# Graph network, last layer: rows turned on TensorE and multiplied with all sixteen weight blocks, harmonics applied by VectorE behind the multiplication

## The chip, the cores and the metric

One core of a Trainium2 chip runs the whole program. The metric is the device time of one execution in microseconds (us); lower is better.

## The reference

Four graph layers follow one another on 100,000 nodes with 32 features and 25,000 edges; after each comes a residual and a layer norm over the 32 features. The edges are sorted by destination. The change touches the last layer only:

```python
def _L3_gnn_ref(node_features, edge_vectors, edge_index, W, b):
    sources, targets = (edge_index[0], edge_index[1])
    Y = real_sh_l3(edge_vectors)                       # 16 harmonics per edge
    msg = node_features[sources][:, :, None] * Y[:, None, :]
    agg = jax.ops.segment_sum(msg, targets, num_segments=n_atoms)
    out = agg.reshape(n_atoms, -1) @ W + b             # W: (32 features * 16 harmonics, 32)
    return out
...
x = _layernorm(x + _L3_gnn_ref(x, edge_attr_3, edge_index, L3_gnn_W, L3_gnn_b), axis=-1)
```

For one edge with source row f (32 values) and harmonics Y (16 values) the message is the sum over k of Y[k] times (f times W's block k), 32 values. Messages of one destination are summed; the sum can come after the multiplication, as both are linear.

## The kernel before

The 25,000 edges are padded to 49 groups of 512 (`NG` = 49), each group four chunks of 128 edges (`GC` = 4). A layer is a software pipeline over the groups. Every engine runs its own program, written by `steps(engine, [(stage, lag), ...])`: in step t the engine works on group t - lag of each stage, in the order in which the list names them, and it does not start step t + 1 before step t is through. Stages put together in one inner tuple on VectorE are woven: their instructions alternate, the first ones of all stages going out in the order of the list. Engines wait for each other by semaphores whose counts are named in `tick`, `need` and `wait_ge`. `tick` on TensorE skips counts of zero and below.

In the last layer the stages before the change are, by engine:

- GpSimd (POOL): `fetch("l3")`, lag 0, four indirect DMAs that gather the group's source rows into `row` (L595, four slots, s = g mod 4; it waits until VectorE has spread the group that last held the slot); `put("l3")`, lag 8, four indirect DMAs that write finished rows from `wide` to `out` (L609). A small copy (L555) takes a window of indices every fourth group for each of the two.
- VectorE (DVE), woven: `unfan3` lag 2, `scan_sum` lag 4, `variance` lag 7, `invert` lag 8, `spread3` lag 0. `spread3` multiplies the row by the 16 harmonics (L1850, 2,048 values per partition, the tile `spread` in `early`) and turns the result in 32 by 32 blocks (L1854, into `fan` in `late`). `scan_sum` is the running segment sum over 512 edges (L1691). `variance` (L1712) and `invert` (L1720) belong to the layer norm.
- TensorE (PE): `turn_sums` lag 5, `turn_msg` lag 3, `project3` lag 1. `project3` runs sixteen matmuls with 128 rows and 128 columns of weights (L924), `w3_d` being the weights block-diagonally; `turn_msg` (L889) turns messages so that the scan can run along the edges; `turn_sums` (L806, L809, L811) turns the sums back, with the residual and bias, into a z bank.
- ScalarE (ACT): `scale_out` lag 8 (L1133), `deviation` lag 7 (L1122), `move_z` lag 6 (L1114, L1115), which reads the z bank.

The z bank of a layer is set by

```python
z_bank = lambda tag, s: psum[7] if tag == "l1" else psum[7 * (s % 2)]
```

so the last layer has two, PSUM banks 0 and 7, and `turn_sums` of group g waits (L802) until ScalarE has read the z of group g - 2. Layer 1 has one z bank and waits for the z of group g - 1. The order of layer 1 on TensorE is `weights1` 0, `radial1` 1, `turn_msg` 2, `turn_sums` 4, and on VectorE `scan_sum` 3, `variance` 6, `invert` 7, `couple1` 1; `couple1` multiplies radial weights out of PSUM with couplings in SBUF (L1781, L1787) and sums them (L1793, L1794, L1797).

Of the kernel before, what the change touches and what calls it, by code (L numbers as in the profile page):

```python
# [9 lines left out]
ALU = mybir.AluOpType  # L10
ACT = mybir.ActivationFunctionType
AX = mybir.AxisListType.X

P = 128
F = 32
# [3 lines left out]
GC = 4  # L19
# [164 lines left out]
def steps(eng, stages, n=NG, start=0, stop=None, unroll=UNROLL):  # L184

    stages = [s if isinstance(s[0], tuple) else (s,) for s in stages]  # L190
    deep = max(lag for together in stages for _, lag in together)
    rounds = unroll // UNROLL
    first = -(-(deep + 4) // unroll) * unroll
    last = n // unroll * unroll

    def step(t, at):
        for together in stages:
            running = []
            for stage, lag in together:
                if isinstance(t, int):  # L200
                    g = t - lag
                    if 0 <= g < n:
# [12 lines left out]
    for t in range(start, first if looped else stop):
        step(t, 0)
    if looped:
        with eng.Fori(first // unroll, last // unroll) as i:
            for at in range(unroll):
                step(i, at)  # L220
        for t in range(last, stop):
            step(t, 0)

def build(nc, x, src, dst, attr, weight, w0, fcw, fcb, bias0, w1, b1, w2, b2, wq, wk, wv, wout, w3, b3, out):
    ctx = ExitStack()
    with ctx:
# [131 lines left out]
        msg = sb("msg", [P, FEW, GC, F])  # L359
        ends = msg  # L360

        spread = def_[:, 0:16 * GC * F]
        fan = late[:, 0:2 * 16 * GC * F].rearrange("p (t e) -> p t e", t=2)
        w3_d = zs_flat.rearrange("p (k m) -> p k m", k=16)

        *base_f, bof, bmf, brf, short_x = carve(kept_g[:, :, :].rearrange("p c k -> p (c k)"),
                                                (2 * BJ * F,) * 3 + (2 * BJ * 2 * F, 24 * BJ, 8 * BJ, BL * F))
# [30 lines left out]
        norm0 = sqrt(4.0 * pi) / sqrt(16.0)  # L398
        norm1 = sqrt(4.0 * pi) * sqrt(3.0) / sqrt(32.0)

        z_bank = lambda tag, s: psum[7] if tag == "l1" else psum[7 * (s % 2)]

        block = ctx.enter_context(nc.Block())

# [1 line left out]
        def _(sp):  # L406
# [123 lines left out]

            steps(sp, [(put_rows, 0), (flags("l2", flag_row(cont_d[1]), "l2_scanned"), 0), (results("l2", 1), 10)])
            release("l2", "l2_scanned")
            sp.wait_ge(S("diagonal_zero"), 1)
            for q in range(4):
                sp.dma_start(w3_d[q * F:(q + 1) * F, :, q * F:(q + 1) * F], w3.rearrange("(f k) o -> f k o", k=16))\
                  .then_inc(S("w3_in"), 16)
            steps(sp, [(flags("l3", flag_row(cont_d[1]), "l3_scanned"), 0)])

        @block.gpsimd
        def _(pool):  # L540
# [40 lines left out]
            def fetch(tag, sources, free, down=False):  # L581

                def load(g, s, k, turn):
                    for name in free:
                        hold(S(name), g - FEW + 1)
                    if tag in ("l0", "geo", "l1", "l2"):
                        hold(rows_kept.sem(s), rows_kept.after(tag, s, k))
                    if s == 0:
                        window("win", phases.index(tag), win[:, turn], [rows for _, rows, _ in sources], g, k, down)
                    slot = FEW - 1 - s if down else s  # L590
                    for j, (tab, _, col) in enumerate(sources):
                        for c in range(GC):
                            wdt = tab.shape[1]
                            dest = row[:, s, c, col:col + wdt]
                            pool.indirect_dma_start(dest, None, tab, bass.IndirectOffsetOnAxis(win[:, turn, j, slot, c:c + 1], 0))\  # L595
                                .then_inc(rows_in.sem(s), 16)
                return load
# [53 lines left out]
            for b in range(2):  # L651
# [7 lines left out]
            settled("l0")  # L659
            results_out("l2")  # L660
            pool.wait_ge(S("rows_ready"), 1)
            steps(pool, [(fetch("l3", [(states, get_3, 0)], ["l3_spread"]), 0),
                         (put("l3", put_o, lambda s, c: wide[:, s, c, 0:F]), 8)], unroll=2 * UNROLL)
            settled("l3")

# [37 lines left out]
        def _(pe):  # L703
# [94 lines left out]
            def turn_sums(tag):  # L798

                def f(g, s, k):  # L800
                    tick(S(f"{tag}_scanned"), g + 1)
                    tick(S(f"{tag}_zread"), g if tag == "l1" else g - 1)  # L802
                    if tag == "l1":
                        tick(rows_kept.sem(s), rows_kept.after(tag, s, k + 1))
                    z = z_bank(tag, s)[:, 0:GC * F]
                    pe.matmul(z.rearrange("p (c f) -> p c f", c=GC), (ident2 if tag == "l2" else ident)[:, :],  # L806
                              kept[:, bass.ds(g * GC, GC), F:2 * F], start=True, stop=False)
                    if tag == "l3":
                        pe.matmul(z, ones[:, :], bias4[:, 1, :, :].rearrange("p c f -> p (c f)"), start=False, stop=False)  # L809
                    for c in range(GC):  # L810
                        last = pe.matmul(z[:, c * F:(c + 1) * F], agg[:, s, c * P:(c + 1) * P], centring[:, :],  # L811
                                         start=False, stop=(c == GC - 1))
                    last.then_inc(S(f"{tag}_z"), 1)
                return f
# [102 lines left out]

            def project3(g, s, k):

                tick(S("l3_fanned"), g + 1)  # L920
                tick(S("l3_unfanned"), g - 1)
                v3 = fan[:, s % 2, :].rearrange("p (c k e) -> p k c e", c=GC, k=16)
                for q in range(16):
                    last = pe.matmul(psum[1 + s % 2][:, 0:P].rearrange("p (c e) -> p c e", c=GC), w3_d[:, q, :], v3[:, q, :, :],  # L924
                                     start=(q == 0), stop=(q == 15))
                last.then_inc(S("l3_projected"), 1)

            pe.wait_ge(S("w3_in"), 64)
            steps(pe, [(turn_sums("l3"), 5), (turn_msg("l3", "l3_unfanned"), 3), (project3, 1)])

        @block.scalar
        def _(act):
# [105 lines left out]
            act.activation(mix2[:, :], psum[3][:, 0:F], ACT.Copy, scale=1.0 / HEADS).then_inc(S("att_made"), 1)  # L1038

            def move_rows(tag, width, after, lag):
                def f(g, s, k):
                    act.wait_ge(S(f"{tag}_turned"), g + 1)
                    need(act, S(after), g - FEW + 1)
                    act.copy(xt[0:width, s, :], psum[0][0:width, :]).then_inc(S(f"{tag}_xt"), 1)
                return f

# [11 lines left out]
            def base_next(g, s, k):  # L1059
# [1 line left out]

            base = [(base_next, 0), (later(base_store), 3), (later(base_square("base2_step", 2, BASE2_LINKS, "base_squares4")), 2),
                    (later(base_square("base1_step", 3, BASE1_LINKS, "base_squares")), 1), (later(base_radii4), 2), (later(base_radii), 1)]
            scores0 = [(move_rows("l0", 2 * F, "l0_sps", 0), 0), (move_score("l0", 5, 0, False), 1)]
            steps(act, base, n=BT - AHEAD, stop=SCORE_AT - AHEAD)
            for t in range(SCORE_AT, BT + 3):
                steps(act, base, n=BT - AHEAD, start=t - AHEAD, stop=t - AHEAD + 1)
# [100 lines left out]
            softmax_moves(1)  # L1168
            steps(act, [(scale_out("l2"), 7), (deviation("l2"), 6), (move_z("l2"), 5), (move_weighted("l2"), 0)])

            steps(act, [(scale_out("l3"), 8), (deviation("l3"), 7), (move_z("l3"), 6)])

        @block.vector
        def _(dve):
# [663 lines left out]
            steps(dve, [((scan_sum("l2", lambda s: psum[3 + s]), 3), (variance("l2"), 6), (invert("l2"), 7)), (weigh("l2", 1, slice(0, F)), 0)])  # L1838

            dve.wait_ge(S("l2_msg"), NG)
            dve.wait_ge(S("l2_done"), NG)
            v.memset(w3_d[:, :, :], 0.0).then_inc(S("diagonal_zero"), 1)

            def spread3(g, s, k):

                chain = Chain(dve, S("l3_spread"), g)
                dve.wait_ge(rows_in.sem(s), rows_in.after("l3", s, k + 1))
                need(dve, S("l3_fanned"), g)
                yield chain(v.tensor_tensor(spread.rearrange("p (c q f) -> p c q f", c=GC, q=16),  # L1850
                                            row[:, s, :, 0:F].unsqueeze(2).to_broadcast([P, GC, 16, F]),
                                            kept_g[:, bass.ds(g * GC, GC), AT_HAR:AT_HAR + 16].unsqueeze(3).to_broadcast([P, GC, 16, F]), ALU.mult))
                need(dve, S("l3_projected"), g - 1)
                v.transpose(fan[:, s % 2, :], spread).then_inc(S("l3_fanned"), 1)  # L1854

            def unfan3(g, s, k):

                dve.wait_ge(S("l3_projected"), g + 1)
                need(dve, S("l3_msg"), g - FEW + 1)
                v.transpose(msg[:, s, :, :].rearrange("p c f -> p (c f)"), psum[1 + s % 2][:, 0:P]).then_inc(S("l3_unfanned"), 1)  # L1860
                yield from ()

            steps(dve, [((unfan3, 2), (scan_sum("l3", lambda s: psum[5 + s % 2]), 4), (variance("l3"), 7), (invert("l3"), 8), (spread3, 0))])

# [17 lines left out]
```

## Time and profile before

| | |
|---|---|
| three runs | 3086.01, 3089.93, 3094.05 us (median 3089.93) |
| the profiled execution | 3085.84 us, span 3084.0 us |
| busy over the span | DVE 72%, POOL 68%, PE 56%, PEld 43%, ACT 16% |
| last layer, first gather to end | about 2464 to 3084 us |

### The profile page before, as it was taken

The page shows a single profiled execution, that of the slowest core. Times are in us where ns is not written, and L with a number is a line of the kernel's source. Part 1 is how long each engine was busy: PE and PEld are TensorE (multiplying, and loading weights), DVE is VectorE, ACT ScalarE, POOL GpSimd, SP SyncE. Part 2 cuts the span into 40 slices and gives each one's busy share as a digit, 9 for nine tenths or more (in the row PEclk, how much of TensorE's full clock was granted, in tenths as well). Part 3 has the DMA queues.
Part 4 walks back from the last instruction along what each step waited for, and adds up shares of the span by engine and source line. Part 5 has one row for each costly group of instructions (what it writes and reads, how often), then busy time and mean ns, then how long its engine had stood idle before and what let it go on. Part 6 is the DMA issues. An engine that isn't in the chain of part 4 may idle for free.

```text
span 3084.0 us, 36036 instructions
## 1 busy us (share of the span) xinstructions
PE 1720.2 (56%) x7305; PEld 1335.1 (43%) x7305; DVE 2206.8 (72%) x4861; ACT 503.2 (16%) x1758; POOL 2092.6 (68%) x2109
## 2 busy tenths in 40 slices
PE   0001110244418888688888886555388666666663
PEld 0000000144415555466666664444255465665653
DVE  6599978988878888799999996555643365445442
ACT  0001100222211111122222221000243301111111
POOL 7777777577646662676666662777577777777776
PEclk9999995555555555555555555555675587777776
DMA  8712221577613332111111111222122200000000
GB/s 63 72 45 57 50 48 24 141 165 164 159 43 65 76 77 65 34 26 26 26 25 25 25 26 23 38 38 36 25 47 47 52 15 14 16 15 15 15 16 11
DMA packets 408370, 150.47 MB, mean 49 GB/s; under 512 B 326006, under 2 KB 382217, under 8 KB 408296
## 3 DMA queue, kind: packets, MB, share of 16 engines
q1 hardware_dynamic: 301024, 67.19, 10.6%
q0 software_dynamic: 62720, 39.11, 8.0%
q10 hardware_dynamic: 44552, 43.40, 6.5%
q14 instruction: 54, 0.44, 0.0%
q8 instruction: 20, 0.33, 0.0%
HBM read 67.42 MB, written 66.20 MB: 43 GB/s over the span
## 4 chain that ended last, share of the span: by engine, by line
DVE 41%; issue 27%; POOL 19%; PE 4%; DMA 4%; ACT 2%; DVEq 1%; another core or an unknown queue 1%; POOLq 1%; ACTq 0%; SPq 0%
POOL row L595 11%; POOL out L609 7%; DVE late L1787 5%; DVE early L1427 3%; DVE msg L1797 3%; DVE early L1428 2%; DVE early L1691 2%; DMA row<-states,win 2%; DVE early L1850 2%; DVE late L1770 2%; DVE msg L1794 1%; PE bank L781 1%; DMA row<-edge_x,win 1%; DVE early L1319 1%
## 5 line engine op out<-in xcount | busy, mean ns | idle before, releaser
L595 POOL DMA_INDIRECT row<-states,win x784 | 780.9, 996 | 319.7 <-issue 219.5
L627 POOL DMA_INDIRECT row<-in_x,win x392 | 393.4, 1004 | 126.2 <-issue 115.2
L924 PE MATMUL bank<-late,zs 128*128 128x128 f32 x1568 | 275.1, 357 | 219.1 <-DVE msg L1860 192.9
L924 PEld LDWEIGHTS bank<-late,zs 128*128 128x128 f32 x1568 | 267.7, 270 | 230.3 <-issue 230.3
L1691 DVE TENSOR_TENSOR_SCAN early<-flag,early,bank 32x512 f32<-32x512 f32 x192 | 241.1, 1256 | 149.2 <-DMA flag<-cont_d 70.3
L609 POOL DMA_INDIRECT out<-early,win_p x196 | 261.3, 1333 | 74.1 <-issue 57.8
L1850 DVE TENSOR_TENSOR early<-row,kept_g 128x2048 f32<-128x2048 f32 x49 | 112.5, 2296 | 271.5 <-DMA row<-states,win 271.5
L713 PE MATMUL bank<-ident,early 128*128 128x128 f32 x116 | 38.5, 445 | 433.1 <-DVEq L1441 373.9
L595 POOL DMA_INDIRECT row<-res_g,win x196 | 209.1, 1067 | 91.1 <-issue 50.6
L595 POOL DMA_INDIRECT row<-edge_x,win x196 | 208.7, 1065 | 91.1 <-issue 51.5
L609 POOL DMA_INDIRECT out<-row,win_p x196 | 204.6, 1044 | 89.8 <-issue 57.2
L811 PE MATMUL bank<-centring,early 32*128 32x32 f32 x1176 | 215.9, 333 | 0.0
L713 PEld LDWEIGHTS bank<-ident,early 128*128 128x128 f32 x116 | 17.4, 205 | 453.5 <-DVEq L1441 330.8
L811 PEld LDWEIGHTS bank<-centring,early 32*128 32x128 f32 x1176 | 203.3, 256 | 19.8 <-issue 17.2
L1787 DVE TENSOR_TENSOR late<-bank,late 128x768 f32<-128x768 f32 x196 | 178.1, 950 | 10.1 <-DVE late L1787 9.8
L880 PE MATMUL bank<-w2r,zs 65*128 65x256 f32 x392 | 178.6, 636 | 1.5 <-DVEq L1796 1.5
L761 PE MATMUL bank<-ident,row 128*64 128x128 f32 x196 | 50.7, 414 | 215.8 <-DMA row<-edge_x,win 138.8
L781 PE MATMUL bank<-zs,mix 128*32 128x512 f32 x196 | 161.4, 921 | 4.6 <-ACT zs L1101 4.6
L1133 ACT ACTIVATE kept<-cent,rad 128x32 f32 (+1 forms) x392 | 93.8, 310 | 357.1 <-DVE rad L1720 357.1
L771 PEld LDWEIGHTS bank<-ident,xw 128*128 128x128 f32 x392 | 64.4, 202 | 201.3 <-issue 201.3
L806 PE MATMUL bank<-kept,ident 128*128 (+1 forms) x294 | 87.2, 390 | 105.5 <-ACT sqr L1115 105.4
L880 PEld LDWEIGHTS bank<-w2r,zs 65*128 65x128 f32 x392 | 125.2, 335 | 29.8 <-issue 3.9
(368 smaller groups left out, 3865.9 us busy)
## 6 DMA issues: line engine op xcount, KB each, us to landing
flag<-cont_d SPq DMA_DIRECT2D x196, 64.0 KB
states<-early SPq DMA_DIRECT2D x49, 256.0 KB, 2.4
row<-states,win POOLq DMA_INDIRECT x784
kept_g<-in_x ACTq DMA_DIRECT2D x39, 320.0 KB, 3.8
states<-kept_g ACTq DMA_DIRECT2D x39, 320.0 KB, 4.1
out<-kept_g ACTq DMA_DIRECT2D x39, 320.0 KB, 4.6
row<-in_x,win POOLq DMA_INDIRECT x392
edge_x<-row SPq DMA_DIRECT2D x49, 128.0 KB, 2.6
```

The lines of the kernel that those rows point to most:

```text
L595: pool.indirect_dma_start(dest, None, tab, bass.IndirectOffsetOnAxis(win[:, turn, j, slot, c:c + 1], 0))\
L609: pool.indirect_dma_start(out, bass.IndirectOffsetOnAxis(win_p[:, turn, s, c:c + 1], 0), of(s, c), None, bounds_check=N - 1, oob_is_err=Fa ...
L627: pool.indirect_dma_start(row[:, s, c, j * F:(j + 1) * F], None, x, bass.IndirectOffsetOnAxis(win[:, turn, j, s, c:c + 1], 0))\
L781: pe.matmul(psum[3 + s][0:F, :], mix[:, :], zs[:, s, :], start=True, stop=True)\
L811: last = pe.matmul(z[:, c * F:(c + 1) * F], agg[:, s, c * P:(c + 1) * P], centring[:, :], start=False, stop=(c == GC - 1))
L880: last = pe.matmul(psum[1 + pair][:, c * 256:(c + 1) * 256], hid[:, s, at:at + P], w2r[:, 0:256], start=True, stop=True)
L924: last = pe.matmul(psum[1 + s % 2][:, 0:P].rearrange("p (c e) -> p c e", c=GC), w3_d[:, q, :], v3[:, q, :, :], start=(q == 0), stop=(q == 15))
L1133: last = act.activation(to, cent[:, s, c, :], ACT.Copy, scale=rad[:, s, 1, c:c + 1])
L1427: v.tensor_tensor(o[:, :, 0, :], i[:, :, 0, :], i[:, :, 1, :], ALU.min)
L1691: v.tensor_tensor_scan(agg[:, s, :], flag[:, s, :], bank(s)[0:F, :], 0.0 if first else agg[:, (s - 1) % FEW, GE - 1:GE], ALU.mult, ALU.add)\
L1787: last = v.tensor_tensor(prod1[:, c, :, :, :], rad1.unsqueeze(2).to_broadcast([P, 8, 3, F]), cpl1[:, b, c, :, :].unsqueeze(1).to_broadcast ...
L1850: yield chain(v.tensor_tensor(spread.rearrange("p (c q f) -> p c q f", c=GC, q=16), row[:, s, :, 0:F].unsqueeze(2).to_broadcast([P, GC, 16 ...
```

## The change

VectorE no longer prepares the operand. TensorE turns the gathered rows (`turn_rows`, lag 0, out to PSUM bank 0), ScalarE moves them to `xt` (`move_rows`, lag 0), and `project3` (lag 1) multiplies each chunk's 32 by 128 turned rows with all sixteen weight blocks at once, 512 columns, into PSUM banks 1 to 4. VectorE's `couple3` (lag 1) multiplies these by the harmonics and sums over the sixteen, in two pairs of chunks. The z bank of the last layer becomes bank 7 alone, as bank 0 now holds the turned rows, and `turn_sums` waits for the z of the group just ahead. The lags behind the projection shrink by one; `put` stays at 8. The weights are loaded by one DMA instead of four, after the weighed values of layer 2 are out of `zs`, and laid out anew by one ScalarE copy; the clearing of `w3_d` is gone.

```diff
@@ -398,7 +397,7 @@
-        z_bank = lambda tag, s: psum[7] if tag == "l1" else psum[7 * (s % 2)]
+        z_bank = lambda tag, s: psum[7] if tag in ("l1", "l3") else psum[7 * (s % 2)]
@@ -530,10 +529,8 @@
-            sp.wait_ge(S("diagonal_zero"), 1)
-            for q in range(4):
-                sp.dma_start(w3_d[q * F:(q + 1) * F, :, q * F:(q + 1) * F], w3.rearrange("(f k) o -> f k o", k=16))\
-                  .then_inc(S("w3_in"), 16)
+            sp.wait_ge(S("l2_msg"), NG)
+            sp.dma_start(w3_rows.rearrange("f (k o) -> f k o", k=16), w3.rearrange("(f k) o -> f k o", k=16)).then_inc(S("w3_in"), 16)
@@ -659,7 +656,7 @@
-            steps(pool, [(fetch("l3", [(states, get_3, 0)], ["l3_spread"]), 0),
+            steps(pool, [(fetch("l3", [(states, get_3, 0)], ["l3_turned"]), 0),
                          (put("l3", put_o, lambda s, c: wide[:, s, c, 0:F]), 8)], unroll=2 * UNROLL)
@@ -799,7 +796,7 @@
-                    tick(S(f"{tag}_zread"), g if tag == "l1" else g - 1)
+                    tick(S(f"{tag}_zread"), g if tag in ("l1", "l3") else g - 1)
@@ -917,16 +914,16 @@
             def project3(g, s, k):
 
-                tick(S("l3_fanned"), g + 1)
-                tick(S("l3_unfanned"), g - 1)
-                v3 = fan[:, s % 2, :].rearrange("p (c k e) -> p k c e", c=GC, k=16)
-                for q in range(16):
-                    last = pe.matmul(psum[1 + s % 2][:, 0:P].rearrange("p (c e) -> p c e", c=GC), w3_d[:, q, :], v3[:, q, :, :],
-                                     start=(q == 0), stop=(q == 15))
-                last.then_inc(S("l3_projected"), 1)
-
-            pe.wait_ge(S("w3_in"), 64)
-            steps(pe, [(turn_sums("l3"), 5), (turn_msg("l3", "l3_unfanned"), 3), (project3, 1)])
+                tick(S("l3_xt"), g + 1)
+                for c in range(GC):
+                    if c % 2 == 0:
+                        tick(S("l3_multiplied"), g * 2 + (c // 2 - 1))
+                    last = pe.matmul(psum[1 + c][:, :], xt[0:F, s, c * P:(c + 1) * P], w3_cols, start=True, stop=True)
+                    if c % 2:
+                        last.then_inc(S("l3_projected"), 1)
+
+            pe.wait_ge(S("w3_made"), 1)
+            steps(pe, [(turn_rows("l3", F), 0), (turn_sums("l3"), 4), (turn_msg("l3", "l3_coupled"), 2), (project3, 1)])
@@ -1168,7 +1165,9 @@
-            steps(act, [(scale_out("l3"), 8), (deviation("l3"), 7), (move_z("l3"), 6)])
+            act.wait_ge(S("w3_in"), 16)
+            act.copy(w3_cols.rearrange("f (o k) -> f o k", k=16), w3_rows.rearrange("f (k o) -> f o k", k=16)).then_inc(S("w3_made"), 1)
+            steps(act, [(move_rows("l3", F, "l3_projected", 2), 0), (scale_out("l3"), 7), (deviation("l3"), 6), (move_z("l3"), 5)])
@@ -1838,29 +1837,24 @@
-            dve.wait_ge(S("l2_msg"), NG)
+            def couple3(g, s, k):
+
+                chain = Chain(dve, S("l3_couple_step"), g * 3)
+                need(dve, S("l3_msg"), g - FEW + 1)
+                for pair in range(2):
+                    dve.wait_ge(S("l3_projected"), g * 2 + (pair + 1))
+                    for c in range(2):
+                        last = v.tensor_tensor(prod3[:, pair, c, :, :], psum[1 + 2 * pair + c][:, :].rearrange("p (o k) -> p o k", k=16),
+                                               kept_g[:, bass.ds(g * GC + (2 * pair + c), 1), AT_HAR:AT_HAR + 16].to_broadcast([P, F, 16]),
+                                               ALU.mult)
+                    yield chain(last)
+                    dve.sem_inc(S("l3_multiplied"), 1)
+                    last = v.tensor_reduce(msg[:, s, 2 * pair:2 * pair + 2, :], prod3[:, pair, :, :, :], AX, ALU.add)
+                yield chain(last)
+                dve.sem_inc(S("l3_coupled"), 1)
...
-            steps(dve, [((unfan3, 2), (scan_sum("l3", lambda s: psum[5 + s % 2]), 4), (variance("l3"), 7), (invert("l3"), 8), (spread3, 0))])
+            steps(dve, [((scan_sum("l3", lambda s: psum[5 + s % 2]), 3), (variance("l3"), 6), (invert("l3"), 7), (couple3, 1))])
```

TensorE, one full step of the last layer's pipeline ahead of its loop. Before (the semaphores waited for are in brackets):

```order
L806 MATMUL bank<-kept,ident 128x128 [waits s_l3_scanned,s_l3_zread]
L809 MATMUL bank<-bias,ones 128x128
L811 MATMUL bank<-centring,early 128x32 x4
L889 MATMUL bank<-ident,msg 32x128 [waits s_l3_unfanned,s_l3_scanned]
L889 MATMUL bank<-ident,msg 32x128 x3
L924 MATMUL bank<-late,zs 128x128 [waits s_l3_fanned,s_l3_unfanned]
L924 MATMUL bank<-late,zs 128x128 x15
```

The same place of the changed program (L758 is `turn_rows`, L803 to L808 `turn_sums`, L886 `turn_msg`, L921 `project3`):

```order
L758 MATMUL bank<-ident,row 32x128 [waits s_rows_in1,s_l3_xt]
L758 MATMUL bank<-ident,row 32x128 x3
L803 MATMUL bank<-kept,ident 128x128 [waits s_l3_scanned,s_l3_zread]
L806 MATMUL bank<-bias,ones 128x128
L808 MATMUL bank<-centring,early 128x32 x4
L886 MATMUL bank<-ident,msg 32x128 [waits s_l3_coupled,s_l3_scanned]
L886 MATMUL bank<-ident,msg 32x128 x3
L921 MATMUL bank<-zs,xt 128x512 [waits s_l3_xt,s_l3_multiplied]
L921 MATMUL bank<-zs,xt 128x512
L921 MATMUL bank<-zs,xt 128x512 [waits s_l3_multiplied]
L921 MATMUL bank<-zs,xt 128x512
```

`project3` stays last in the step; it is now behind `turn_sums`, whose wait for `s_l3_zread` names the group just ahead, and behind `turn_msg`, whose wait is now for VectorE's sum.

VectorE, one step in the last layer's loop of the changed program (L1690 scan, L1711 variance, L1719 reciprocal, L1847 the products, L1852 the sums over sixteen):

```order
L1690 SCALAR_TENSOR_TENSOR early<-flag,early,bank 32x512 [waits s_l3_scanned,s_l3_z]
L1710 REGISTER_ALU
L1711 TENSOR_REDUCE sums<-sqr 128x4 [waits s_l3_zread]
L1719 RECIPROCAL rad<-rad 128x4 [waits s_l3_rad]
L132 ISA
L1845 ISA [waits s_l3_msg]
L1847 ISA [waits s_l3_projected]
L1847 TENSOR_TENSOR early<-bank,kept_g 128x512
```

In this place the program before had the scan, variance and reciprocal between `unfan3` and `spread3`, and `spread3` waited for the gathered rows; now the last stage of the step waits for TensorE's `project3` of the same step.

## Rows read from the trace of the kernel before

**Rows 1.** Sums by stretch, last layer: us; PE, PEld, DVE, ACT, POOL busy; clock; DMA.

```profile
2470.00:3036.00 566.00, 365.80 (x2302) 346.22 (x2302) 299.62 (x279) 62.59 (x299) 436.58 (x382) 0.78 0.07 15
```

**Rows 2.** Timeline of GpSimd, last layer: start us, us, instruction, idle before.

```profile
2529.95 1.01 POOL L609 DMA_INDIRECT out<-early,win_p  x1 [0.92 <-POOL win_p L555]
...
2651.77 2.97 POOL L609 DMA_INDIRECT out<-early,win_p  x1 [0.30 <-issue]
...
2657.62 0.99 POOL L595 DMA_INDIRECT row<-states,win  x1 [0.30 <-issue]
...
2662.69 1.02 POOL L609 DMA_INDIRECT out<-early,win_p  x1 [0.30 <-issue]
...
3023.15 1.02 POOL L609 DMA_INDIRECT out<-early,win_p  x1 [0.93 <-POOL win_p L555]
...
3039.04 0.98 POOL L609 DMA_INDIRECT out<-early,win_p  x1 [2.05 <-ACT early L1133]
```

**Rows 3.** Timeline of VectorE, last layer: first group, one in the middle, last group.

```profile
2471.17 2.29 DVE L1850 TENSOR_TENSOR early<-row,kept_g 128x2048 f32<-128x2048 f32 x1 [13.95 <-DMA row<-states,win]
...
2651.58 2.29 DVE L1850 TENSOR_TENSOR early<-row,kept_g 128x2048 f32<-128x2048 f32 x1 [4.68 <-DMA row<-states,win]
...
3035.45 0.32 DVE L1860 STREAM_TRANSPOSE msg<-bank 128x128 f32<-128x128 f32 x1 [5.17 <-PE bank L924]
...
3037.02 0.15 DVE L1720 RECIPROCAL rad<-rad 128x4 f32<-128x4 f32 x1
```

**Rows 4.** Timeline of VectorE, layer 1: one step's products, sums and norm.

```profile
1501.87 0.69 DVE L1781 TENSOR_TENSOR late<-bank,late 128x512 f32<-128x512 f32 x1 [0.19 <-DVE late L1777]
1502.48 1.81 DVE L1787 TENSOR_TENSOR late<-bank,late 128x768 f32<-128x768 f32 x2
...
1506.25 1.74 DVE L1793 TENSOR_REDUCE msg<-late 128x48 f32<-128x1536 f32 x1
1507.90 0.68 DVE L1794 TENSOR_REDUCE msg<-late 128x32 f32<-128x512 f32 x1
...
1510.62 1.27 DVE L1691 TENSOR_TENSOR_SCAN early<-flag,early,bank 32x512 f32<-32x512 f32 x1 [0.38 <-DVE msg L1797]
1511.82 0.25 DVE L1712 TENSOR_REDUCE sums<-sqr 128x4 f32<-128x128 f32 x1
1512.00 0.16 DVE L1720 RECIPROCAL rad<-rad 128x4 f32<-128x4 f32 x1
```

**Rows 5.** Timeline of GpSimd, layer 1, during the same products.

```profile
1503.02 0.95 POOL L595 DMA_INDIRECT row<-states,win  x1 [0.30 <-issue]
```

**Rows 6.** Timeline of TensorE, layer 1: what follows that step's norm.

```profile
1514.32 0.79 PE L806 MATMUL bank<-kept,ident 128*128 x2 [2.00 <-ACT sqr L1115]
1515.04 1.91 PE L811 MATMUL bank<-centring,early 32*128 32x32 f32 x8
1516.88 1.97 PE L864 MATMUL bank<-ident,wcol 128*64 128x128 f32 x8
```

**Rows 7.** Timeline of TensorE in layer 0, layer 2's query stage, layer 2's value stage.

```profile
1041.50 0.79 PE L792 MATMUL bank<-bias,ones 1*128 1x128 f32 x2
1042.09 1.75 PE L794 MATMUL bank<-ident,early 32*128 32x32 f32 x8
...
2054.33 1.01 PE L901 MATMUL bank<-ident,msg 128*32 128x128 f32 x4 [1.99 <-DVE msg L1807]
2055.28 2.07 PE L909 MATMUL bank<-mqk,early 32*128 32x128 f32 x8
...
2374.10 1.04 PE L781 MATMUL bank<-zs,mix 128*32 128x512 f32 x2
...
2380.44 1.92 PE L781 MATMUL bank<-zs,mix 128*32 128x512 f32 x2
```

**Rows 8.** Sums by stretch: layer 1, then layer 2's query stage.

```profile
1400.00:1600.00 200.00, 168.40 (x594) 135.67 (x594) 185.48 (x306) 40.82 (x166) 127.45 (x133) 0.50 0.14 25
...
2000.00:2150.00 150.00, 87.50 (x350) 64.14 (x350) 82.99 (x117) 0.00 (x0) 111.06 (x124) 0.50 0.21 38
```

More of the change, by code:

```diff
@@ L360, in build @@
         ends = msg
-        spread = def_[:, 0:16 * GC * F]
-        fan = late[:, 0:2 * 16 * GC * F].rearrange("p (t e) -> p t e", t=2)
-        w3_d = zs_flat.rearrange("p (k m) -> p k m", k=16)
+        prod3 = def_.rearrange("p (s c o k) -> p s c o k", s=2, c=2, o=F)
+        w3_rows, w3_cols = (zs_flat[0:F, n * 16 * F:(n + 1) * 16 * F] for n in range(2))
         *base_f, bof, bmf, brf, short_x = carve(kept_g[:, :, :].rearrange("p c k -> p (c k)"),
@@ L1038, in _, with move_rows @@
             act.activation(mix2[:, :], psum[3][:, 0:F], ACT.Copy, scale=1.0 / HEADS).then_inc(S("att_made"), 1)
-            def move_rows(tag, width, after, lag):
+            def move_rows(tag, width, after, each):
                 def f(g, s, k):
                     act.wait_ge(S(f"{tag}_turned"), g + 1)
-                    need(act, S(after), g - FEW + 1)
+                    need(act, S(after), each * (g - FEW + 1))
                     act.copy(xt[0:width, s, :], psum[0][0:width, :]).then_inc(S(f"{tag}_xt"), 1)
@@ L1063, in _ @@
                     (later(base_square("base1_step", 3, BASE1_LINKS, "base_squares")), 1), (later(base_radii4), 2), (later(base_radii), 1)]
-            scores0 = [(move_rows("l0", 2 * F, "l0_sps", 0), 0), (move_score("l0", 5, 0, False), 1)]
+            scores0 = [(move_rows("l0", 2 * F, "l0_sps", 1), 0), (move_score("l0", 5, 0, False), 1)]
             steps(act, base, n=BT - AHEAD, stop=SCORE_AT - AHEAD)
@@ L1838, in _ @@
             steps(dve, [((scan_sum("l2", lambda s: psum[3 + s]), 3), (variance("l2"), 6), (invert("l2"), 7)), (weigh("l2", 1, slice(0, F)), 0)])
-            dve.wait_ge(S("l2_msg"), NG)
-            dve.wait_ge(S("l2_done"), NG)
[L1843 to L1861, printed above, removed]
-            steps(dve, [((unfan3, 2), (scan_sum("l3", lambda s: psum[5 + s % 2]), 4), (variance("l3"), 7), (invert("l3"), 8), (spread3, 0))])
+            def couple3(g, s, k):
[12 more added lines that the diff above has]
+                dve.sem_inc(S("l3_coupled"), 1)
```

## The prediction

> **What bounds the kernel now.** Three views were read. The sums by stretch come first, to see which engine has no room in the last layer: GpSimd is busy 437 of 566 us, TensorE 366, VectorE 300 [rows 1]. The timeline of GpSimd says more than its share: ahead of nearly every indirect DMA stand 0.30 us of issue and no wait for another engine [rows 2], so GpSimd is full and the last layer runs at its pace. Its first finished rows go out at 2529.95 and those of the fortieth group after at 3023.15: 493.2 us for 40 steps, 12.33 us a step. In a step stand four fetches (2657.62 to 2662.69, 5.07 us) and four puts. One of the puts takes 2.97 us instead of 1.02. It starts 0.19 us into VectorE's 2.29 us product of two SBUF operands and ends 0.87 us after it [rows 2, 3]. About 2 us of a step are therefore a product on VectorE holding up GpSimd.
>
> The timelines of VectorE and TensorE in layer 1 are read last, since that layer already has the changed form: products out of PSUM, sums on VectorE, one z bank, and a wait for the z just ahead.
>
> **What the change removes.** The 2.29 us product and the turn behind it go, and with them what held GpSimd up. In layer 1 a DMA that starts amid a product of PSUM with SBUF takes 0.95 us, undisturbed [rows 4, 5]; the new products have such operands. GpSimd's own step would be 5.07 for the fetches, the same with 0.03 more a DMA for the puts (5.2), and about 0.4 for the two index copies in every four steps (0.92 us ahead of L609 instead of 0.30, and the copy itself): 10.6 us. That is worth having only if nothing else needs more than 10.6. The clearing of the weight tile and three of four weight loads go as well; they cost nothing before, as VectorE then idled 13.95 us until the first gathered rows landed at 2471.17 [rows 3], and the new load and copy have the same cover.
>
> **What it adds, at the lower clock.** `project3` is now four plain fp32 matmuls of 512 columns, eight instructions. A pair of such took 1.92 us in the value stage of layer 2 at the lower clock and 1.04 at the higher one [rows 7]. The 0.88 us between the two is half of what follows the clock, so at 1.2 GHz a pair has 1.7 to 1.76 us of columns and 0.16 to 0.2 behind them. I take 0.853 an instruction (1,024 cycles) and 0.21: 8 times 0.853 is 6.83, 7.04 to the end of the last. At 2.4 GHz it is 3.4 and 0.2. `turn_sums` has 0.72 for the residual (L806 to L811), 0.59 for the bias (L792 to L794) and 1.84 for the four sums (L811 to L864), 3.15 us [rows 6, 7]. `turn_msg` and `turn_rows` are each a turn of four blocks like L901: 0.95 us to the next start [rows 7]. TensorE alone thus needs 0.95 + 3.15 + 0.95 + 6.83 = 11.9 us a step.
>
> The contraction has only 32 rows, so most of the array stands idle under it. The query stage, with weights of 32 rows and turns of 32 columns, is the nearest stage in form, and its clock is 0.50 at 58% busy; layer 1, with 65-row weights as its largest part, is at 0.50 at 84% busy. The last layer before had 128 by 128 weights and 0.78 [rows 1, 8]. I take 0.50.
>
> The Trainium skill (TensorE: Matmul & The Clock Gate, Part 1) says that the throttled state is the default and that sustained activity releases it; by that a fuller TensorE would be given 2.4 GHz. Layer 1's row disagrees for such shapes, and what the other outcome would give is the second rival below.
>
> **What it chains.** This decides. In step t TensorE does `turn_rows` t, `turn_sums` t-4, `turn_msg` t-2, `project3` t-1. `turn_sums` t-4 waits for the z of t-5. ScalarE reads that z in its step t, behind `scale_out` t-7 and `deviation` t-6, which wait for VectorE's reciprocal and variance of step t. VectorE starts step t when `couple3` t-2 is through, and that is fed by `project3` t-2, the last thing TensorE did in step t-1. So nothing but `turn_rows` can overlap; each step is one round over three engines. Queued behind TensorE's wait are `turn_msg` and `project3`, for which VectorE waits. In layer 1 the same wait stands, 2.00 us [rows 6], but there the projection comes ahead of `turn_sums`, and VectorE has work meanwhile.
>
> The round, from the last column of `project3`:
>
> - VectorE: 0.04 to start; two products, 0.61 to the second (L1781 to the next start) and 0.69, 1.30; 0.19 until an instruction that waits for them starts (ahead of L1781); a sum of 1,024 values, between 0.68 (512) and 1.74 (1,536), in proportion 1.21; 0.38 to the scan; 1.20, 0.18 and 0.16 for scan, variance and reciprocal [rows 4]. Together 4.66.
> - ScalarE and the way to TensorE: reciprocal's end 1512.16 to L806 at 1514.32, 2.16 [rows 4, 6]. The same four instruction kinds stand between.
> - TensorE: 3.15 + 0.95 + 7.04 = 11.14.
>
> Sum 17.96, say 18.0 us a step, against 12.33.
>
> **The sum.** Row 0 is in at 2471.2. The first steps lack parts of the round. Projection 0 needs row 1 fetched (about 2477 with GpSimd undisturbed) and one turn: its end 2485. Projections 1 and 2 each follow VectorE's 2.8, one turn and 7.04, 10.9 us: 2507. The next two have `turn_sums` in TensorE's order but no wait for the norm, and part of its 3.15 lies beside VectorE: about 11.5 us each, 2530 for projection 4. From then 44 rounds of 18.0, the first 1 us shorter: 791, so projection 48 ends at 3321 where it ended at 3035.45 before [rows 3]. The end: before, the reciprocal's end (3037.17) to the put it released was 1.87 us, at 3039.04, and 44.96 us remained of the 3084.0, for seven groups. Now six groups are left, as the lags are one shorter: 44.96 less 5.2 and less the 1.2 us that the first of them then waited, 38.6, starting 4.66 + 1.87 after the projection. Span 3321 + 6.5 + 38.6 = 3366. The profiled execution took 1.84 us more than its span, 3085.84, and the median of the runs shown lies 4.1 above it, within their spread. **Forecast 3368 us**, 9% slower. Its own range is 3315 to 3420: 1.1 us to either side on a round.
>
> **The rivals.** First, faster: the chain is looser than I read it and TensorE quick enough, so that GpSimd's freed time shows. A gain of 1.72 us on each of 40 steps, 69 us, gives 3015 us. It needs every round below 10.6 us. Against it: even at 2.4 GHz the round below is above that. The Trainium skill (SBUF — State Buffer, who interferes with whom) states that a VectorE instruction with two SBUF inputs blocks a GpSimd instruction that reads SBUF and one with a single SBUF input does not; the trace agrees (2.97 against 0.95 us), and that rule by itself would give this rival's time.
>
> Second, the clock rises. In TensorE's part 3.15 becomes about 1.55, 0.95 becomes 0.45 and the second pair's projection hides under VectorE's first pair: 1.9 from the step's `project3` start to the first pair's end. VectorE then has both pairs in the round, 1.30 + 0.19 + 1.17 more: 7.32. With 2.16 this is 13.4 us, 44 rounds 590, and with shorter first steps (projection 4 at 2513) the time is 3150 us. Partly raised clocks lie between.
>
> Third, the waits on the norm are hidden and TensorE's 11.9 us at 1.2 GHz are the bound: 44 times 11.9 from 2530 is 3054, plus 45.2 and 1.84: 3101 us. The order of TensorE's steps speaks against it.
>
> Fourth, no change that can be told apart (0.3% is about what a measurement of this kernel can resolve): a round that happens to equal 12.33 us.
>
> **How the numbers follow.** The forecast has 0.68, a clock partly or wholly at 2.4 GHz 0.14, TensorE-bound 0.07, faster 0.06, no change 0.02, a round longer still, above 3420 us, 0.03. The range 3150 to 3420 holds the first two, 0.82. Faster by over 0.3% 0.06, within 0.3% 0.02, slower 0.92.
>
> **What would show it.** In the trace of the changed kernel: GpSimd's DMAs all near 1 us but with waits of some 7 us a step ahead of a fetch or put; `project3` as x8 of about 7.0 us; the clock at 0.50; TensorE idle about 5.9 us ahead of L803, released by ScalarE's L1112; VectorE idle ahead of L1847 for TensorE; the distance of two L803 18 us. The prediction is wrong if L803 finds its z read already, or if `project3` takes 3.6 us.

## The result and the profile after

The changed kernel takes 3362.07 us (median of four runs, 3357.2 to 3368.47) against 3087.97 us of the kernel before on the same chip: a ratio of 1.0891, 95% interval 1.0862 to 1.0921. It is 9% slower; the forecast was 3368. The profiled execution took 3357.2 us, span 3355.4.

The sums by stretch for the steady part of the last layer, the columns as in [rows 1]: TensorE is busy 510 of 750 us, GpSimd 327, and the clock stands at its lower level.

```profile
2550.00:3300.00 750.00, 510.05 (x1184) 256.06 (x1183) 274.97 (x378) 85.13 (x335) 326.54 (x350) 0.50 0.05 10
```

No engine is full. What bounds the layer is seen by laying one step of four timelines side by side. TensorE, changed kernel, one step from its z matmul to the next:

```profile
2762.25 0.79 PE L803 MATMUL bank<-kept,ident 128*128 x2 [5.64 <-ACT sqr L1112]
2762.97 0.79 PE L806 MATMUL bank<-bias,ones 1*128 1x128 f32 x2
2763.56 1.75 PE L808 MATMUL bank<-centring,early 32*128 32x32 f32 x8
2765.24 1.03 PE L886 MATMUL bank<-ident,msg 128*32 128x128 f32 x4
2766.20 7.19 PE L921 MATMUL bank<-zs,xt 32*128 32x512 f32 x8
2773.32 1.03 PE L758 MATMUL bank<-ident,row 128*32 128x128 f32 x4
2780.54 0.79 PE L803 MATMUL bank<-kept,ident 128*128 x2 [6.18 <-ACT sqr L1112]
```

The projection ends at 2773.39, and but for the turn of the next rows TensorE then idles until ScalarE has read the z (L1112). VectorE in the same step:

```profile
2770.14 1.29 DVE L1847 TENSOR_TENSOR early<-bank,kept_g 128x512 f32<-128x512 f32 x2 [9.78 <-PE bank L921]
2771.58 1.22 DVE L1852 TENSOR_REDUCE msg<-early 128x64 f32<-128x1024 f32 x1 [0.15 <-DVE early L1847]
2773.55 1.29 DVE L1847 TENSOR_TENSOR early<-bank,kept_g 128x512 f32<-128x512 f32 x2 [0.75 <-PE bank L921]
2774.99 1.22 DVE L1852 TENSOR_REDUCE msg<-early 128x64 f32<-128x1024 f32 x1 [0.15 <-DVE early L1847]
2777.12 1.27 DVE L1690 TENSOR_TENSOR_SCAN early<-flag,early,bank 32x512 f32<-32x512 f32 x1 [0.91 <-DVE msg L1852]
2778.32 0.25 DVE L1711 TENSOR_REDUCE sums<-sqr 128x4 f32<-128x128 f32 x1
2778.49 0.15 DVE L1719 RECIPROCAL rad<-rad 128x4 f32<-128x4 f32 x1
```

It has been waiting 9.78 us for the projection, finishes the sums of that group, and only then comes to the scan, variance and reciprocal. These release ScalarE:

```profile
2778.76 0.96 ACT L1130 ACTIVATE early<-cent,rad 128x32 f32<-128x32 f32 x4 [3.72 <-DVE rad L1719]
2779.63 0.28 ACT L1119 ACTIVATE rad<-sums,eps_t 128x4 f32<-128x4 f32 x1
2779.82 0.24 ACT L1111 COPY cent<-bank 128x128 f32<-128x128 f32 x1
2779.96 0.27 ACT L1112 ACTIVATE sqr<-bank 128x128 f32<-128x128 f32 x1
```

Its last instruction ends at 2780.23, and TensorE's z matmul starts at 2780.54. Each engine works while the two others wait: one round. GpSimd stands outside it:

```profile
2770.58 0.96 POOL L592 DMA_INDIRECT row<-states,win  x1 [0.30 <-issue]
2771.84 0.94 POOL L592 DMA_INDIRECT row<-states,win  x1 [0.30 <-issue]
2780.64 1.01 POOL L606 DMA_INDIRECT out<-early,win_p  x1 [7.86 <-ACT early L1130]
```

Its DMAs take about 1 us, also the one at 2770.58, which starts inside VectorE's product of 2770.14, and the 2.97 us of [rows 2] is nowhere: the longest of the 196 puts takes 1.02 us. But in this step it waits 7.86 us for finished rows.

### The profile page after: what moved, and what is told of

Read it like the earlier page. It is cut to its first block, busy times and chain, and to the rows that moved or that the text cites. A ratio compares the mean times of both kernels' runs of the same rounds, so it can differ in the third digit from the quotient of the medians.

```text
span 3355.4 us, 34804 instructions
## 1 busy us (share of the span) xinstructions
PE 1933.9 (58%) x6325; PEld 1275.7 (38%) x6325; DVE 2219.9 (66%) x5007; ACT 531.7 (16%) x1808; POOL 2008.7 (60%) x2109
## 4 chain that ended last, share of the span: by engine, by line
DVE 39%; issue 20%; PE 20%; POOL 11%; ACT 3%; DMA 2%; DVEq 2%; another core or an unknown queue 1%; ACTq 0%; POOLq 0%; SPq 0%
PE bank L921 10%; POOL row L592 7%; DVE late L1786 5%; POOL out L606 4%; DVE early L1426 3%; PE bank L808 2%; DVE msg L1796 2%; DVE early L1427 2%; DVE msg L1852 2%; DVE early L1690 2%; DVE late L1769 1%; PE bank L886 1%; DVE early L1847 1%; PE bank L803 1%
## 5 line engine op out<-in xcount | busy, mean ns | idle before, releaser
L1847 DVE TENSOR_TENSOR early<-bank,kept_g 128x512 f32<-128x512 f32 x196 | 126.3, 686 | 508.3 <-PE bank L921 508.3
L606 POOL DMA_INDIRECT out<-early,win_p x196 | 194.7, 993 | 328.4 <-ACT early L1130 257.3
L1690 DVE TENSOR_TENSOR_SCAN early<-flag,early,bank 32x512 f32<-32x512 f32 x192 | 243.0, 1266 | 170.1 <-DMA flag<-cont_d 69.6
L921 PE MATMUL bank<-zs,xt 32*128 32x512 f32 x392 | 352.4, 1076 | 0.0
L803 PE MATMUL bank<-kept,ident 128*128 (+1 forms) x294 | 106.4, 463 | 365.4 <-ACT sqr L1112 365.4
L808 PE MATMUL bank<-centring,early 32*128 32x32 f32 x1176 | 253.0, 372 | 0.0
L808 PEld LDWEIGHTS bank<-centring,early 32*128 32x128 f32 x1176 | 243.9, 302 | 19.9 <-issue 17.7
L758 PE MATMUL bank<-ident,row 128*64 128x128 f32 (+1 forms) x392 | 101.4, 414 | 238.0 <-DMA row<-edge_x,win 135.2
L803 PEld LDWEIGHTS bank<-kept,ident 128*128 128x128 f32 x294 | 70.9, 299 | 418.4 <-issue 417.5
L921 PEld LDWEIGHTS bank<-zs,xt 32*128 32x128 f32 x392 | 122.1, 326 | 173.2 <-issue 173.2
L758 PEld LDWEIGHTS bank<-ident,row 128*64 128x64 f32 (+1 forms) x392 | 49.0, 148 | 321.6 <-issue 311.5
L1042 ACT COPY xt<-bank 64x512 f32<-64x512 f32 (+1 forms) x98 | 56.2, 573 | 634.2 <-PE bank L758 634.0
```

The source lines that it names most:

```text
L606: pool.indirect_dma_start(out, bass.IndirectOffsetOnAxis(win_p[:, turn, s, c:c + 1], 0), of(s, c), None, bounds_check=N - 1, oob_is_err=Fa ...
L758: last = pe.transpose(psum[0][0:width, c * P:(c + 1) * P], row[:, s, c, 0:width], ident[:, :])
L921: last = pe.matmul(psum[1 + c][:, :], xt[0:F, s, c * P:(c + 1) * P], w3_cols, start=True, stop=True)
L1690: v.tensor_tensor_scan(agg[:, s, :], flag[:, s, :], bank(s)[0:F, :], 0.0 if first else agg[:, (s - 1) % FEW, GE - 1:GE], ALU.mult, ALU.add)\
L1847: last = v.tensor_tensor(prod3[:, pair, c, :, :], psum[1 + 2 * pair + c][:, :].rearrange("p (o k) -> p o k", k=16), kept_g[:, bass.ds(g * ...
```

## The experiments

Theory: the last layer is a round over three engines, closed by the wait of `turn_sums` for the z just ahead while `turn_sums` stands ahead of `project3`; the lower clock adds to its length. The rivals: TensorE's own work alone, the hand-over through PSUM alone, and the single z bank by itself. Each ratio below is to the kernel before on the same chip. Three dots mark lines left out of a diff or a view.

### turn_sums last in TensorE's step

```diff
-            steps(pe, [(turn_rows("l3", F), 0), (turn_sums("l3"), 4), (turn_msg("l3", "l3_coupled"), 2), (project3, 1)])
+            steps(pe, [(turn_rows("l3", F), 0), (turn_msg("l3", "l3_coupled"), 2), (project3, 1), (turn_sums("l3"), 4)])
```

> Changed kernel with one edit: on TensorE, turn_sums stands last in the step (behind project3) instead of second; all waits are the same. Theory (the round over three engines, closed by the wait for the z just ahead): project3 and turn_msg no longer stand behind that wait, so VectorE, ScalarE and TensorE overlap, and TensorE's own 11.9 us a step at 1.2 GHz is the bound: about 3101 us, 3085 to 3130, with hardly any idle time ahead of the z matmul and x8 of project3 still at 7.2 us. Rival (the step is long because VectorE and TensorE hand over to each other through PSUM anyway, whatever the place of turn_sums): 3300 us or more. If the clock rises in the denser stream: about 3015 us.

Measured: 3101.35 us against 3086.32, ratio 1.0054 (1.0037 to 1.0072): still 0.5% slower than the kernel before. Moving one entry of a list gives back 261 us of the loss. TensorE's timeline now has no wait ahead of the z matmul, and its sums by stretch show an engine that never rests, at the lower clock:

```profile
2768.28 0.80 PE L803 MATMUL bank<-kept,ident 128*128 x2
...
2772.10 1.06 PE L886 MATMUL bank<-ident,msg 128*32 128x128 f32 x4
2773.09 7.19 PE L921 MATMUL bank<-zs,xt 32*128 32x512 f32 x8
2780.22 0.80 PE L803 MATMUL bank<-kept,ident 128*128 x2
```

```profile
2550.00:3000.00 450.00, 450.00 (x1062) 235.17 (x1061) 248.86 (x342) 76.36 (x298) 299.88 (x321) 0.50 0.08 15
```

From z matmul to z matmul are 11.94 us, the 11.9 that the prediction summed for TensorE alone. So the round was the cause, and under it lies a second bound.

### Two z banks, the order kept

```diff
-        z_bank = lambda tag, s: psum[7] if tag in ("l1", "l3") else psum[7 * (s % 2)]
+        z_bank = lambda tag, s: psum[7] if tag == "l1" else psum[6 + s % 2] if tag == "l3" else psum[7 * (s % 2)]
...
-                    tick(S(f"{tag}_zread"), g if tag in ("l1", "l3") else g - 1)
+                    tick(S(f"{tag}_zread"), g if tag == "l1" else g - 1)
...
-                    tick(S(f"{tag}_scanned"), g - 1)
+                    tick(S(f"{tag}_scanned"), g if tag == "l3" else g - 1)
...
-                        last = pe.transpose(psum[5 + s % 2][0:F, c * P:(c + 1) * P], msg[:, s, c, :], ident[:, :])
+                        last = pe.transpose(psum[5 if tag == "l3" else 5 + s % 2][0:F, c * P:(c + 1) * P], msg[:, s, c, :], ident[:, :])
...
-            steps(dve, [((scan_sum("l3", lambda s: psum[5 + s % 2]), 3), (variance("l3"), 6), (invert("l3"), 7), (couple3, 1))])
+            steps(dve, [((scan_sum("l3", lambda s: psum[5]), 3), (variance("l3"), 6), (invert("l3"), 7), (couple3, 1))])
```

> Changed kernel with the order kept, but the z of the last layer has two banks again (6 and 7) and turn_sums waits for the z of two groups ahead; to free bank 6 the turned messages have one bank (5), so turn_msg waits for the scan just ahead. Theory (the wait for z closes the round, not the order as such): ScalarE's norm leaves the chain; what is left is project3 7.04, products and sums 2.7, hand-over and scan 1.65, turn_msg 0.96, together 12.4 us a step: about 3125 us, 3105 to 3150. Rival (the place of turn_sums ahead of project3 costs its 3.15 us in any case, on top): 15.5 us a step, about 3260 us.

Measured: 3145.46 us, ratio 1.0195 (1.0166 to 1.0225). The wait for z closes the round, not the order as such: `turn_sums` now runs in the gap, and the wait has gone to `turn_msg`, for the scan.

```profile
2766.58 0.64 PE L803 MATMUL bank<-kept,ident 128*128 x2
...
2770.96 1.01 PE L886 MATMUL bank<-ident,msg 128*32 128x128 f32 x4 [1.47 <-DVE early L1690]
2771.90 7.19 PE L921 MATMUL bank<-zs,xt 32*128 32x512 f32 x8
...
2779.85 0.63 PE L803 MATMUL bank<-kept,ident 128*128 x2
...
2783.70 1.01 PE L886 MATMUL bank<-ident,msg 128*32 128x128 f32 x4 [0.95 <-DVE early L1690]
2784.64 6.34 PE L921 MATMUL bank<-zs,xt 32*128 32x512 f32 x7
```

A step is 12.74 us here (2771.90 to 2784.64); one step in four is 13.27, as the one between the two z matmuls. The expectation had 12.4 and missed by 20 us. Most of that is in every step: `project3` takes 7.19 us for 7.04, its end to the end of the sums 2.81 for 2.7, and hand-over and scan 1.80 for 1.65, together with `turn_msg` 12.74, about 15 us over 44 rounds. The long steps add 5 us more: in them VectorE starts its scan 0.90 us after the sums instead of 0.38, as in the step of the changed kernel above (0.91). What holds the scan up in one step of four is not shown.

### The harmonics in PSUM, on the kernel before

```diff
+                dve.wait_ge(S("l3_har"), g + 1)
...
-                                            kept_g[:, bass.ds(g * GC, GC), AT_HAR:AT_HAR + 16].unsqueeze(3).to_broadcast([P, GC, 16, F]), ALU.mult))
+                                            psum[3 + s % 2][:, 0:GC * 16].rearrange("p (c q) -> p c q", c=GC).unsqueeze(3).to_broadcast([P, GC, 16, F]), ALU.mult))
...
+            def harmonics3(g, s, k):
+                need(act, S("l3_spread"), g - 1)
+                act.copy(psum[3 + s % 2][:, 0:GC * 16].rearrange("p (c q) -> p c q", c=GC),
+                         kept_g[:, bass.ds(g * GC, GC), AT_HAR:AT_HAR + 16]).then_inc(S("l3_har"), 1)
...
-            steps(act, [(scale_out("l3"), 8), (deviation("l3"), 7), (move_z("l3"), 6)])
+            steps(act, [(harmonics3, 0), (scale_out("l3"), 8), (deviation("l3"), 7), (move_z("l3"), 6)])
```

> Kernel before with one operand moved: ScalarE copies the group's 64 harmonics a partition into PSUM (banks 3 and 4 in turn), and VectorE's product of 2,048 values reads them there, so that it has one SBUF operand instead of two; nothing else is changed. Theory (a VectorE product with two SBUF operands holds up GpSimd's next indirect DMA until it ends, and this, about 1.7 us a step, is all that keeps GpSimd from 10.6 us): no DMA over 1.2 us in the last layer, GpSimd-bound at 10.6 us a step, about 3015 us, 3005 to 3035. Rival A (any long VectorE instruction holds it up): 3086 us, unchanged. Rival B (GpSimd is freed but the chain of product, turn and project3 needs more than 10.6 us, as the TensorE clock falls): 3030 to 3080 us.

Measured: 3015.82 us, ratio 0.9765 (0.9731 to 0.9799): 70 us faster than the kernel before, and the fastest kernel of this study. VectorE's product is as long as ever, 2.29 us, but `early<-row,bank` instead of `early<-row,kept_g`, and the put that starts inside it takes 1.00 us instead of 2.97. None of the 196 puts takes more than 1.03 us, where the kernel before had one of 3.12. VectorE, then GpSimd:

```profile
2658.70 2.29 DVE L1856 TENSOR_TENSOR early<-row,bank 128x2048 f32<-128x2048 f32 x1 [4.85 <-DMA row<-states,win]
```

```profile
2658.22 1.02 POOL L609 DMA_INDIRECT out<-early,win_p  x1 [0.93 <-POOL win_p L555]
2659.54 1.00 POOL L609 DMA_INDIRECT out<-early,win_p  x1 [0.30 <-issue]
```

So the duration of the product is not what holds up GpSimd; its second SBUF operand is. From the first put to the one 40 groups later (2528.74 to 2958.01) a step is 10.73 us, against 12.33 in the kernel before. So most of the 1.7 us a step that the prediction gave to GpSimd is real, 1.6; the change took them too, and lost them in the round.

### The contraction filled up to 128 rows

```diff
+        w3_full = zs_flat[:, 16 * F:2 * 16 * F]
+        xt3 = late[:, 0:FEW * GE].rearrange("p (s e) -> p s e", s=FEW)
...
-                    last = pe.matmul(psum[1 + c][:, :], xt[0:F, s, c * P:(c + 1) * P], w3_cols, start=True, stop=True)
+                    last = pe.matmul(psum[1 + c][:, :], xt3[:, s, c * P:(c + 1) * P], w3_full, start=True, stop=True)
...
+                act.copy(xt3[0:F, s, :], psum[0][0:F, :]).then_inc(S("l3_xt"), 1)
...
+            v.memset(xt3[:, :, :], 1.0)
+            v.memset(w3_full, 0.0).then_inc(S("w3_clear"), 1)
...
```

> Changed kernel with project3's contraction filled up to 128 rows: the weights have zeros in rows 32 to 127 and the turned rows stand in a tile whose other rows are ones, so the products are the same and every matmul has the same columns; only the number of array rows at work is four times as large. It asks for the clock alone. Theory 1 (the lower clock in the last layer goes with weights of few rows): the granted clock rises above 0.6, project3's eight take about 3.6 to 5 us, the round is between 13.4 and 18 us: 3150 to 3300 us. Theory 2 (the idle 6 us a round keep the clock at 0.50 whatever the rows): 3362 us, project3 7.2 us.

Measured: 3296.15 us, ratio 1.0685 (1.0654 to 1.0716). The same columns and the same products, and 66 us less than the changed kernel: with 128 rows in place of 32 the mean granted clock is 0.71 where it was 0.50. TensorE's timeline and the sums of 690 us:

```profile
2775.94 5.51 PE L923 MATMUL bank<-zs,late 128*128 128x512 f32 x8
2781.28 0.60 PE L760 MATMUL bank<-ident,row 128*32 128x128 f32 x4
2788.69 0.79 PE L805 MATMUL bank<-kept,ident 128*128 x2 [6.81 <-ACT sqr L1119]
```

```profile
2550.00:3240.00 690.00, 403.12 (x1163) 239.45 (x1162) 269.67 (x376) 85.04 (x335) 321.10 (x344) 0.71 0.05 11
```

The clock is at its higher level for part of each projection (5.51 us here, 4.5 to 6.2 in the steady steps, instead of 7.19) and is down again when the idle 6.8 us are over, as L805 with its 0.79 us shows. Theory 1 of the expectation holds. The round itself is still there.

### 128 rows and turn_sums last

Both edits above together.

> Both edits together on the changed kernel: turn_sums last in the step, and the contraction of project3 filled up to 128 rows with zero weights. With turn_sums last alone, TensorE was 100% busy over 450 us at a clock of 0.50 and took 11.93 us a step (3101 us); with 128 rows alone the clock went to 1.00 in every burst of project3. Theory (the lower clock goes with the 32-row weights, and nothing but TensorE's time keeps that version from GpSimd's 10.6 us): mean clock above 0.7, TensorE with idle time again, 3015 us, 3010 to 3045. Rival (the clock stays at 0.50 in a stream without pauses): 3101 us, as with turn_sums last alone.

Measured: 3040.79 us against 3094.15, ratio 0.983 (0.9814 to 0.9847). The mean clock is 0.82, and GpSimd is the bound: its puts follow each other at 10.72 us a step (2544.22 to 2972.85 for 40), as with the harmonics in PSUM. The sums of 400 us:

```profile
2550.00:2950.00 400.00, 287.79 (x1058) 166.37 (x1059) 242.64 (x340) 74.82 (x303) 296.91 (x318) 0.82 0.09 17
```

Beside the version with turn_sums last alone, it differs only in the 96 filled rows (zeros in the weights, ones in the operand), so what that version lost against GpSimd's step, 11.93 us against 10.72, was the clock. It is 26 us above the 3015 expected, for which the next experiment has the place.

### The four chunks packed in the array's rows

```diff
-        w3_rows, w3_cols = (zs_flat[0:F, n * 16 * F:(n + 1) * 16 * F] for n in range(2))
+        w3_rows, w3_cols = (zs_flat[:, n * 16 * F:(n + 1) * 16 * F] for n in range(2))
+        xt3 = late[:, 0:FEW * P].rearrange("p (s e) -> p s e", s=FEW)
...
-                    last = pe.matmul(psum[1 + c][:, :], xt[0:F, s, c * P:(c + 1) * P], w3_cols, start=True, stop=True)
+                    last = pe.matmul(psum[1 + c][:, :], xt3[c * F:(c + 1) * F, s, :], w3_cols[c * F:(c + 1) * F, :], start=True, stop=True)
...
+                    last = pe.matmul(psum[0][c * F:(c + 1) * F, 0:P], row[:, s, c, 0:F], ident[:, :], start=True, stop=True)
...
+            steps(pe, [(turn_rows3, 0), (turn_msg("l3", "l3_coupled"), 2), (project3, 1), (turn_sums("l3"), 4)])
...
+                act.copy(xt3[:, s, :], psum[0][:, 0:P]).then_inc(S("l3_xt"), 1)
...
```

> Changed kernel with turn_sums last and project3 packed: the four chunks' turned rows lie in partitions 0, 32, 64 and 96 on (turned by plain matmuls with the identity, eight instructions instead of four), the weights stand four times, once for each quarter of the rows, and the four matmuls of 512 columns use the four quarters of the array's rows. Theory (matmuls in different quarters of the rows run side by side): project3's eight take about 1.9 us at 1.2 GHz instead of 7.2, TensorE needs under 8 us a step, GpSimd is the bound at 10.6 us: 3015 us, 3005 to 3035. Rival (they run one after another): 1.9 + 3.15 + 0.96 + 6.83, 12.8 us a step, about 3140 us, unless the clock rises.

Measured: 3040.1 us, ratio 0.9825 (0.9809 to 0.9842). The four matmuls run side by side, eight instructions of 512 columns in 2.09 us at the lower clock instead of 7.19, and so do the four turns, eight instructions in 0.66 us. TensorE is idle again until rows land:

```profile
2775.23 0.66 PE L933 MATMUL bank<-ident,row 128*32 128x128 f32 x8 [5.85 <-DMA row<-states,win]
2775.81 1.04 PE L889 MATMUL bank<-ident,msg 128*32 128x128 f32 x4
2776.78 2.09 PE L924 MATMUL bank<-zs,late 32*128 32x512 f32 x8
2778.80 0.80 PE L806 MATMUL bank<-kept,ident 128*128 x2
```

The steady step is GpSimd's, as expected: 10.71 us from put to put. The missing 25 us lie ahead of it, on GpSimd's timeline:

```profile
2481.75 1.01 POOL L595 DMA_INDIRECT row<-states,win  x1 [0.86 <-POOL win L555]
...
2547.39 0.20 POOL L555 COPY win_p<-put_o 128x16 int32<-128x16 int32 x1 [19.38 <-ACT early L1146]
2548.50 1.01 POOL L609 DMA_INDIRECT out<-early,win_p  x1 [0.92 <-POOL win_p L555]
```

With the harmonics in PSUM the same three places read:

```profile
2474.23 1.01 POOL L595 DMA_INDIRECT row<-states,win  x1 [0.86 <-POOL win L555]
...
2527.63 0.19 POOL L555 COPY win_p<-put_o 128x16 int32<-128x16 int32 x1 [7.18 <-ACT early L1133]
2528.74 1.01 POOL L609 DMA_INDIRECT out<-early,win_p  x1 [0.92 <-POOL win_p L555]
```

All fetches that the lags allow are out by 2528, and GpSimd waits 19.38 us for the first finished rows (20.1 with 128 rows and turn_sums last, 7.18 with the harmonics in PSUM). The first put starts at 2548.50 here and at 2528.74 there: 20 of the 25 us. Of these 7.5 lie ahead of the layer and are not this kernel's: its first fetch starts at 2481.75 against 2474.23, and the kernel before is slower on this chip too, 3094.15 us against the 3086.32 from whose chip the 3015 was taken. The other 12 are the longer way of the first group through the pipeline, 66.75 us from first fetch to first put instead of 54.51.

### The single z bank alone, on the kernel before

```diff
-        z_bank = lambda tag, s: psum[7] if tag == "l1" else psum[7 * (s % 2)]
+        z_bank = lambda tag, s: psum[7] if tag in ("l1", "l3") else psum[7 * (s % 2)]
...
-                    tick(S(f"{tag}_zread"), g if tag == "l1" else g - 1)
+                    tick(S(f"{tag}_zread"), g if tag in ("l1", "l3") else g - 1)
```

> One part of the change alone, on the kernel before: the last layer has one z bank (7) and turn_sums, first in TensorE's step, waits for the z of the group just ahead; nothing else is changed. It closes the same kind of round: project3's end, unfan, scan, variance, reciprocal 1.7 us, ScalarE and back 2.2, turn_sums, turn_msg and project3 5.75 at 2.4 GHz and 10.7 at 1.2 GHz. Theory: 9.6 to 14.6 us a round by the clock, so no loss if the clock is high at the start of each (GpSimd's 12.33 covers it), and 3086 to 3190 us; at a mean clock of 0.75 about 12.3, 3090 us. Rival (a single z bank is costly by itself whatever the projection): 3200 us or more.

Measured: 3155.28 us, ratio 1.0197 (1.018 to 1.0214). TensorE:

```profile
2705.69 0.79 PE L806 MATMUL bank<-kept,ident 128*128 x2 [3.92 <-ACT sqr L1115]
...
2709.51 6.03 PE L924 MATMUL bank<-late,zs 128*128 128x128 f32 x32
2719.34 0.79 PE L806 MATMUL bank<-kept,ident 128*128 x2 [3.80 <-ACT sqr L1115]
```

The same two entries in the kernel before, without a wait and at the higher clock:

```profile
2650.76 0.39 PE L806 MATMUL bank<-kept,ident 128*128 x2
...
2662.99 0.39 PE L806 MATMUL bank<-kept,ident 128*128 x2
```

The round is 13.65 us here, over GpSimd's 12.33, with 3.9 us of idle time, behind which the z matmuls run at the lower clock (0.79 us, against 0.39). The mean clock is 0.64 over the steady 500 us, not the 0.75 at which the expectation had no loss. A single z bank costs 61 us even with the old projection, and the rival of 3200 us and more is out. With the new projection, all of it at the lower clock, the same wait costs 217 us (two z banks) or 261 (turn_sums last).

## Why the prediction held

- **What bounds the kernel now.** GpSimd at 12.33 us a step, 1.7 of it a held-up put: shown by the harmonics in PSUM, 70 us faster where the sum had 69. The step there is 10.73 us where 10.6 was summed, so 64 us come from the 40 steps; that the total is so close is in part luck with the start and the end.
- **What goes.** The put is no longer held up (1.00 to 1.02 us), and this is worth nothing while the round is longer than GpSimd's own step: GpSimd waits 6 to 8 us a step instead.
- **What it adds.** `project3` 7.19 us where 7.04 was summed; `turn_sums` 2.99 (2762.25 to 2765.24) for 3.15; TensorE alone 11.94 for 11.9, shown with turn_sums last. The clock stayed at 0.50 over the whole layer. The rival of a higher clock did not come about. That the 32 rows kept it down was an argument in the prediction, and the two kernels with 128 rows show it. The Trainium skill's rule that sustained activity releases the clock (TensorE: Matmul & The Clock Gate, Part 1) does not hold in this case: with turn_sums last, TensorE was busy 450 of 450 us at 0.50.
- **What it chains.** The round is seen step by step, and both ways to open it (the order, the z banks) removed 217 to 261 us. Its length is 17.75 us in the mean: projection 4 ends at 2527.16 and projection 48 at 3308.33, 781.2 us for 44. The sum had 17.96. The terms that were off: the way from reciprocal to z matmul is 1.90 us (2778.64 to 2780.54) where layer 1's 2.16 was taken, and 0.16 less in `turn_sums`; against them stand 0.15 more in `project3` and the half microsecond ahead of the scan in one step of four, which the sum did not have. So the steady steps are 17.7 us and, one in four, 18.3. That the mean is within 0.2 us of the sum owes something to errors that cancel.
- **The sum.** Projection 48 ended at 3308.33 and not at 3321; 10 us of this are the rounds and 3 the first steps, whose first rows landed at 2466.87, not at 2471.17. The end took 47.1 us where 45.1 was summed.

The expectations for the experiments missed in size three times: by 20 us with two z banks, and by 25 and 26 us in the two changed versions bound by GpSimd, whose start was taken from the kernel before. The packed version, at 3040.1 us, lies outside its expected 3005 to 3035.

## What to carry to other kernels

Before a buffer is halved, follow its wait through all engines: which stage of which step frees it, and what stands in that engine's order ahead of the freeing. If the way leads back to the stage that waits behind the buffer, the step is the sum of the engines and no longer the longest of them; often the order of two stages decides it. And when TensorE is given matmuls with few rows, price them at the lower clock too, as the 32-row ones here were never given the higher one, or pack them side by side in the rows.

## What the runs showed of the hardware

- `project3` with 32-row weights, TensorE 100% busy: granted clock 0.50 throughout 450 us. The same matmuls with 128 rows, 96 of them zero weights: every `project3` of the steady steps is shorter than 7.19 us, and the mean clock is 0.71 with idle gaps and 0.82 with turn_sums last.
- Plain fp32 matmuls of 32 rows and 512 columns at four different row quarters, each into its own PSUM bank, took 2.09 us for four (eight instructions), against 7.19 one behind the other, both at the lower clock: 3.4 times as fast.
- A VectorE product with two SBUF operands holds up an indirect DMA of GpSimd that starts inside it, until 0.87 us after its end (2.97 us in all); with one operand in PSUM the product has the same 2.29 us and the DMA 1.00.
